# A strided drain of PSUM: ScalarE walks each bank of the triangle product in another order

### What is the reference?

```python
def triangle(z):                       # z: (1, 128, 128, 32), already normed per channel
    zn = layernorm(z)                  # over the 32 channels
    a = sigmoid(zn @ Wga + bga) * (zn @ Wla + bla)
    b = sigmoid(zn @ Wgb + bgb) * (zn @ Wlb + blb)
    k = einsum('bimc,bmjc->bijc', a, b)          # one 128x128 product per channel
    return sigmoid(zn @ Wgo + bgo) * (layernorm(k) @ Wlo + blo)

x = x + triangle_0(gn(x))
x = x + triangle_1(gn(x))              # einsum 'bikd,bjkd->bijd', masked
x = x + conv_2(gn(x))
x = x + triangle_3(gn(x))              # einsum 'bikd,bjkd->bijd'
```

### Which lines change?

The source view and the destination view swap their two inner axes. Before, ScalarE read the 512 floats of a bank in the order in which they lie (128 rows of one channel, then the next channel) and wrote each float 128 bytes after the one before. After, it reads row by row: four floats that lie 512 bytes apart in the bank, one of each channel, and it writes these four side by side, the next four 128 bytes further on. The number of instructions, their elements and the layouts of the tiles stay.

```diff
 with act.Fori(0, GROUPS) as g:
     act.wait_ge(s["product"], g + 1)
-    src = ps[:, g, :].rearrange("p (c r) -> p c r", r=SIDE)
+    src = ps[:, g, :].rearrange("p (c r) -> p r c", r=SIDE)
     for dst, f in ((tri, ACT.Copy), (tri_square, ACT.Square)):
-        kept = dst[:, :].rearrange("p (r c) -> p c r", c=CH)[:, bass.ds(g * SPG, SPG), :]
+        kept = by_row(dst[:, :])[:, :, bass.ds(g * SPG, SPG)]
         last = act.activation(kept, src, f, scale=undo[n][:, 1:2])
     last.then_inc(s["tri_kept"], 1)
```

### What does the profiler show before the change?

The page is one execution under the profiler, slowest core; times in us unless marked ns, Lnnn a source line. Parts: engine busy times, 40 slices in busy tenths (PEclk is TensorE's granted clock), DMA queues, the critical chain, the costliest instruction groups (busy, mean ns, idle before and its releaser), DMA issues.

```text
span 331.6 us, 5716 instructions
## 1 busy us (share of the span) xinstructions
PE 265.3 (80%) x1862; PEld 210.8 (64%) x1862; DVE 264.5 (80%) x594; ACT 200.4 (60%) x330; POOL 205.6 (62%) x253
## 2 busy tenths in 40 slices
PE   3789778998696896877986977979769978888691
PEld 2668544697694694444876966954259745477591
DVE  1589988767899889989979995368987988956893
ACT  3508888679535087877695364135464877779540
POOL 2221789996097215896995880089944289993096
PEclk9979999999799799999996999999998999999697
DMA  7400000000000000000000000000000000000024
GB/s 248 175 0 3 1 2 0 3 0 2 0 1 2 0 0 2 0 2 1 0 3 0 2 0 0 2 2 0 0 2 0 2 1 0 2 0 2 1 96 159
DMA packets 2761, 5.93 MB, mean 18 GB/s; under 512 B 304, under 2 KB 432, under 8 KB 2736
## 3 DMA queue, kind: packets, MB, share of 16 engines
q1 hardware_dynamic: 2448, 4.93, 4.1%
q10 hardware_dynamic: 288, 0.68, 0.6%
HBM read 3.51 MB, written 2.10 MB: 17 GB/s over the span
## 4 chain that ended last, share of the span: by engine, by line
DVE 29%; PE 26%; POOL 17%; ACT 14%; issue 8%; DMA 2%; POOLq 1%; ACTq 1%; SPq 0%; DVEq 0%
PE ps L1046 7%; DVE ab L738 4%; DVE strip_raw L720 4%; PE ps L951 4%; ACT gates L513 4%; POOL ab L412 3%; ACT tri L550 3%; ACT square L550 3%; DVE stats L654 3%; PE ps L1006 2%; PE ps L1129 2%; DVE sums L699 2%; POOL strip_raw L452 2%; POOL centred L267 2%; DMA x<-x_grid 2%
## 5 line engine op out<-in xcount | busy, mean ns | idle before, releaser
L1006 PE MATMUL ps<-w_high,square 128*128 128x320 f16 x192 | 53.9, 300 | 13.0 <-DVE ab L738 11.2
L513 ACT ACTIVATE gates<-ps,undo 128x384 f32<-128x384 f32 x96 | 52.7, 581 | 17.6 <-PE ps L1007 16.9
L738 DVE TENSOR_TENSOR ab<-ps,gates 128x256 f32<-128x256 f32 x96 | 52.5, 601 | 8.9 <-ACT gates L513 8.3
L1007 PE MATMUL ps<-w_low,square 128*128 128x320 f16 x192 | 53.6, 299 | 0.0
L412 POOL TENSOR_TENSOR ab<-gates,rstd x22 | 28.1, 1308 | 28.5 <-DVEq L820 28.5
L1006 PEld LDWEIGHTS ps<-w_high,square 128*128 128x128 f16 x192 | 18.6, 97 | 31.2 <-DVE ab L738 19.4
L550 ACT ACTIVATE tri<-ps,undo x24 | 29.2, 1219 | 6.0 <-PE ps L1046 6.0
L399 POOL TENSOR_TENSOR gate_const<-gates,c_out 128x512 f32<-128x512 f32 x22 | 30.4, 1381 | 2.8
L1070 PE MATMUL ps<-w_out_folded,strip_raw 128*128 128x128 f32 x192 | 30.3, 311 | 0.6 <-ACT strip_raw L555 0.6
L951 PE MATMUL ps<-params 128*128 128x256 f32 x104 | 30.8, 444 | 0.0
L400 POOL TENSOR_TENSOR x<-x,gate_const 128x512 f32<-128x512 f32 x22 | 29.0, 1319 | 1.7
(11 more groups left out here) (162 smaller groups left out, 658.0 us busy)
## 6 DMA issues: line engine op xcount, KB each, us to landing
x<-x_grid SPq DMA_DIRECT2D x8, 256.0 KB, 6.4
x_new_grid<-x SPq DMA_DIRECT2D x8, 256.0 KB, 2.1
params<-params_dram SPq DMA_DIRECT2D x1, 713.0 KB, 7.8
params<-params_dram ACTq DMA_DIRECT2D x1, 598.5 KB, 5.9
params<-params_dram ACTq DMA_DIRECT2D x1, 64.0 KB, 4.2
```

The source lines that it names most:

```text
L513: act.activation(dst, src[:, :, :, 0:GATES], ACT.Sigmoid, scale=undo[n][:, 0:1]).then_inc(s["gated"], 1)
L738: dve.tensor_tensor(dst, lin, gate, ALU.mult).then_inc(s["operands"], 1)
L1006: pe.matmul(out, rows, w_high[:, :], start=True, stop=False)
L1007: last = pe.matmul(out, rows, w_low[:, :], start=False, stop=True)
```

### What were the times without the change?

| what | value |
|---|---|
| median of 3 runs | 334.48 us |
| span of the profiled execution | 331.6 us |
| PE busy | 265.3 us (80%) |
| DVE busy | 264.5 us (80%) |
| POOL busy | 205.6 us (62%) |
| ACT busy | 200.4 us (60%) |
| ACT Copy into `tri`, 24 times | 29.2 us, mean 1219 ns |
| ACT Square into `square`, 24 times | 29.4 us, mean 1226 ns |
| share of these two in the chain that ended last | 3% and 3% |

### What was predicted before the run?

ScalarE's drains were taken to set the pace where the change acts, with matmuls and VectorE ending last afterwards. Savings of 4.9 + 3.3 + 4.9 = 13.1 us, of 334.48, gave 321.5 us, range 318 to 334 us.

### What happened to the run time?

Faster: a run takes 2.5% less time than it did.

The changed kernel takes 325.82 us (median of 4 runs, 324.59 to 326.69), the kernel before 334.75 us (4 runs, 332.06 to 336.85). The ratio is 0.975, with a 95% interval of 0.9706 to 0.9795: faster by 2.5%. The profiled execution has a span of 323.4 us, against 331.6 us, so the traces differ by 8.2 us.

What follows compares the result with a forecast made beforehand.

Steps and rivals of the forecast that it cites:

- ScalarE sets the pace before the change, and its scattered write costs 0.43 us, about half a drain: Last triangle's sixteen drains: one per 0.91 us against 0.48 us contiguous, so the scattered write costs about 0.43 us per instruction.
- The jumping read of PSUM is free: ScalarE's drains: reading PSUM in jumps of 512 bytes adds no time; the prediction said no row shows this.
- a read that costs as much as the old write (no change): Drains: the jumping read costs what the scattered write did, so nothing changes; chance of within 1%: 0.16.
- twice as much (355 us): Drains: the jumping read costs 0.86 us, each of 48 drains 0.43 us slower; chance of slower by over 1%: 0.14.
- Runs of four floats are enough: Drain writes: runs of four remove most of the 0.43 us, as VectorE's like reads take 684 ns; pace 0.5 us.
- Other work then ends last, so not all of ScalarE's gain counts: Last triangle: matmuls end at 306.0, VectorE near 306, so 4.9 us of 6 us count; the first triangle the same.
- The middle triangle gives 3.3 us, and GpSimd, idle before `rstd`, passes the gain on in all three: Middle triangle: VectorE still busy with constants, saving 3.3 us; GpSimd's idle time before `rstd` passes all three triangles' gains on.
- What follows the drains on TensorE costs nothing: TensorE's work behind the drains: the prediction gave it no term in the 13.1 us.
- The start of the last triangle: Stretch from the last triangle's moments to its first product: the prediction gave it no term in the 13.1 us.
- The sum forecast: Whole kernel: savings of first, middle and last triangle, 4.9 + 3.3 + 4.9 = 13.1 us, of 334.48.

### Why was the prediction right, and where steps of it were wrong?

**The main cause.** A drain is one ScalarE instruction that takes a PSUM bank, 512 floats in each partition, to SBUF, as it is or squared. Its write of isolated floats, each 128 bytes from the last, made every drain take 0.91 us from start to start; written in runs of four, it takes 0.57 us. With a contiguous read of PSUM, as before, and only the write changed to runs of four, the pace was 0.57 us as well. In the first and the last triangle ScalarE was what the last channel sum waited for, and the stretch from first product to last sum fell from 17.0 to 12.4 us and from 17.1 to 12.5 us. These 4.5 and 4.6 us make up the measured gain, 325.82 us against 334.75, or 8.2 us in the traces: all that was won and lost besides comes to a loss of 0.9 us there. With the middle triangle's old drains put back the kernel took 324.85 us (324.17 to 326.52), no slower than with the new ones (324.59 to 326.69).

- **ScalarE sets the pace before the change, and its scattered write costs 0.43 us, about half a drain.** Right in kind, a little too large: the write cost 0.34 us, and the measured pace is 0.57 us where 0.5 us was forecast. The price had been read against a plain contiguous drain of 0.48 us, one without a scale from a tile. The 0.09 us between is that scale: a fully contiguous drain took 0.57 us with it and 0.48 us with a constant scale. The Trainium skill, "ScalarE: Activation LUTs", section "What ACT_TABLE_LOAD costs", states that each per-partition pointer operand adds about 93 ns; these runs agree, with 0.09 us.
- **The jumping read of PSUM is free.** This was an assumption that no row showed. So this part of the forecast was a guess that came true. In jumps of 512 bytes and with a contiguous write the pace was 0.57 us, and with an isolated-float write 0.92 us, where a contiguous read had 0.91. The rivals, a read that costs as much as the old write (no change) or twice as much (355 us), fell with it.
- **Runs of four floats are enough.** Right, and two are nearly enough: a form with runs of two floats had 0.585 us. The Trainium skill, "SBUF — State Buffer", section "Door 1: The DMA port swizzle", speaks of 16-byte lines in SBUF that need two or more hits each for full bandwidth. The runs agree: one float in a line took 0.91 us for a drain, two 0.585, four 0.57.
- **Other work then ends last, so not all of ScalarE's gain counts.** Right. The first and last triangle were put at 4.9 us each and gave 4.5 and 4.6 us. In the last one the final sum starts 0.6 us behind the end of the accumulating matmuls, after VectorE's own reductions; the two had been forecast to end together.
- **The middle triangle gives 3.3 us, and GpSimd, idle before `rstd`, passes the gain on in all three.** This step failed. The last sum did come 2.8 us nearer to the first product, but now it came while GpSimd still worked on the constants: two VectorE steps with both inputs in SBUF took 1.38 and 1.25 us beside them instead of 0.29 us each, 2.0 us more together. GpSimd's own wait for `rstd` stayed, but only 0.75 us of the 2.8 us reached the point where it begins with `rstd`, and none of it the moments of the next layer. With GpSimd's last two operations left out, in a kernel that has idle-time matmuls besides, the two steps were back at 0.29 us, those moments came 1.8 us earlier, and the median fell from 322.80 to 321.21 us. The Trainium skill, "SBUF — State Buffer", section "SBUF: two separate sides", describes a port pair that a VectorE operation with two SBUF inputs and a GpSimd operation hold in turn, each for its whole length; the trace agrees, since each of the two steps starts after a GpSimd operation has started and ends 0.15 us behind its end.
- **What follows the drains on TensorE costs nothing.** This was put at nothing without a reason, and it failed too. Behind the middle triangle TensorE finished its mixing early, went nearly idle (0.5 us of work in 4 us), and its granted clock fell to 0.50, the 1.2 GHz level, just when the next layer's transposes were what all waited for. With 13 matmuls put into TensorE's pauses there, whose results nothing uses, the clock stayed at 1.00 and the next layer's moments came 1.0 us sooner after GpSimd's begin with `rstd`. The kernel took 322.80 us against 325.82; of these 3.0 us only that 1.0 us is traced to the matmuls. Before the change TensorE's slow stretch (0.50 from 178 to 182 us) lay in the mixing, beside VectorE's work on `rstd`.
- **The start of the last triangle was not in the sum either.** From its moments to its first product the trace of the changed kernel took 49.45 us, the one before 47.73: 1.7 us lost. Over the traces of all eight kernels (before, changed and six variants) this stretch follows the granted clock in its first 8 us (47.1 us at a mean of 1.00, 47.7 to 48.1 at 0.79, 49.4 at 0.57). But the clock fell to a different depth in kernels that do not differ there, so the drains are not shown to have caused this loss; its cause stays open.

The sum forecast was 13.1 us; the medians differ by 8.9 us and the spans of the traces by 8.2 us. In the traces the three triangles gave 4.5 + 2.8 + 4.6 = 11.9 us up to their last sums, and 2.0 + 1.0 + 1.7 = 4.7 us were given back behind them. That leaves 7.2 us of the 8.2 us; the remaining 1 us is small differences in the stretches between, 0.35 us of it before the first product. Of the 4.9 us by which the forecast was too high, 3.5 us are the middle triangle's. As things stand the whole of the gain comes from the first and the last triangle.

### What carries over to other kernels?

When a tile must be written transposed, let the order of the instruction put at least two adjacent floats into each run of the write, and take the jumps on the PSUM side of the read: here that cost nothing. When a stage on the path gets shorter, look at what it now runs beside (operations of GpSimd with VectorE's in SBUF) and at which engine now waits behind it: TensorE's idle time can come back as a slow clock in the stage after. Price the gain of a stage at the next landmark of the whole kernel, not at the end of the stage.

### What did the runs show of the hardware that was not expected?

- From one drain of 512 elements to the next, write runs of two floats (8 bytes) cost ScalarE 0.585 us, four floats 0.57 us, single floats 0.91 us: the step is between one and two floats.
- A read of PSUM in jumps of 512 bytes cost ScalarE nothing beside a contiguous one with a fast write (0.57 us either way), and next to nothing with a slow one (0.92 against 0.91 us).
- A scale taken from a tile instead of a constant costs ScalarE 0.09 us for each instruction in a row of them (0.57 against 0.48 us).
- A VectorE step of 128 elements with both inputs in SBUF took 0.29 us alone and 1.25 to 1.38 us beside GpSimd's operations of 1.3 us.
- Thirteen idle-time matmuls behind the middle triangle, which compute nothing that is used, came with a kernel 3.0 us faster (322.80 against 325.82 us); the traces tie 1.0 us of it to the clock that they kept at 1.00.
- After the same pause of 2.6 us ahead of the last triangle TensorE's mean granted clock over 8 us was 1.00, 0.79 or 0.57, in kernels with the same code there, and 2.3 us of time went with it.
